# Root sums of groups 4 and 6 on GpSimd instead of VectorE in an eight-core decoder layer

## The chip, the cores and the metric

One Trainium2 chip; the same program runs on 8 cores, core b on sequence b of a batch of eight. The metric is the device time in microseconds of the slowest core, and the number that stands for a kernel is the median of its runs.

## The reference, cut to what matters

One decoder layer on x of 256 tokens by 256 features: `x += attn(norm(x))`, then a cross-attention on a context of 77 tokens, then a quantised feed-forward with a convolution. The change lies in the first part, a self-attention whose weights come from a hyperbolic distance:

```python
diff_sq = maximum(q_norm_sq + k_norm_sq - 2.0 * qk, 0.0)
denom = maximum((1.0 - q_norm_sq) * (1.0 - k_norm_sq), 1e-06)
cosh_arg = maximum(1.0 + 2.0 * diff_sq / denom, 1.0)
distance = arccosh(cosh_arg)
attn = softmax(-distance, axis=-1)
out = einsum('bhnm,bhmd->bhnd', attn, v)
```

With u = diff_sq / denom, exp(-distance) is a power of a sum of two roots. The kernel has two forms of it: (sqrt(u) + sqrt(u + 1)) to the power -2, and, with one root only, 1 / (1 + 2 (u + sqrt(u (u + 1)))).

## The kernel before, in words

Work goes in groups of 4 heads (16 heads make `NG` = 4 groups) by one half of the query tokens (128 of 256): groups m = 0 to 3 are the first half, m = 4 to 7 the second. One group is a tile of 128 partitions by 1024 float32 (`U[:, m]`, `S[:, m]`, `R1[:, m]`, all in SBUF). It passes through these steps:

- TensorE computes distances and inverse denominators into PSUM (`pe_group`, L343).
- VectorE makes u from them: L589 and L599, or L595 for groups 0 and 1. These read one operand from PSUM.
- For groups 4 to 7 (`ONE_ROOT`) VectorE also makes u (u + 1) in `dve_x`, L606, whose two inputs both lie in SBUF; groups 4 to 6 in one run of three, group 7 later.
- ScalarE takes the roots (`act_root`, L879 for groups 4 to 7; L882 and L883 for groups 0 to 3) and counts `s_made` up by one for each group.
- The root sum, `add_roots`, L979: U = S + R1 for groups 0 to 3, on GpSimd (`POOL_SUMS`); U = U + S for groups 4 to 7, on VectorE (`DVE_SUMS`, which is all that is not in `POOL_SUMS`). Both inputs and the output lie in SBUF.
- ScalarE takes the logarithm of two groups at a time (`act_ln`, L892) and the exponential (`act_weights`, L896): of groups 4 and 5 in one instruction, of 6 and 7 in one each. Between the roots of groups 4 to 7 and their logarithm it loads another table (L1082).
- TensorE multiplies the weights by V (`pe_pv`, L363, 16 matmuls for a group).

Each engine runs its program strictly in the order in which it is written; semaphores are all that joins them. Around the change the order is this. VectorE: u of group 7, two tiny ones, `dve_x` of group 7, `dve_ot(0)` (L620, a copy out of PSUM of the first half's attention output), sums of groups 4 and 5, `dve_z(0)` (L626 and L628, it normalises that output), sum of group 6, `dve_zT(0)` (L638, copy of its transpose), sum of group 7, then the wait for the output projection of the first half (`y_full`) and its statistics (L226, L232, L234), `dve_x1b`, and `dve_normalise` (L249), which needs the power that GpSimd makes in `pool_rstd` (L244). TensorE: `pe_kv`, `pe_ob(0)` (L371), a residual (L381), three filler matmuls (`pe_warm`, L262), `pe_zT(0)` (L255), three more, `pe_y(0)` (L386), residual, two fillers, `pe_pv` of group 4, `pe_exT(0)` (L255), `pe_pv` of group 5, `pe_qx(0)` (L418), `pe_pv` of groups 6 and 7, then the cross-attention's scores (L431), which VectorE reads for its maxima (L652). GpSimd: the sums of groups 0 to 3, `pool_rstd` of the second norm, and after it the rounding of the feed-forward's weights (L829) and its taps (L987).

Of the kernel before, what the change touches and what calls it, by code (L numbers as in the profile page):

```python
# [40 lines left out]
NG = NH // G  # L41
# [8 lines left out]
ROUND = 12582912.0  # L50
ONE_ROOT = (4, 5, 6, 7)
ACT_RELU = (0, 1)
POOL_SUMS = (0, 1, 2, 3)
IN_B = (1, 3, 5)
CONV_PAIRS = (0, 1)
SILU_ORDER = (0, 2, 3, 1)
# [6 lines left out]
def layer(nc, x, ctxT, wqk, wv, wo, xwq, xbqk, xwkv, xbv, xwo, xbo, w1, cw, cb, w2, ident_d, parity_d, out):  # L63
    with ExitStack() as stack:
# [6 lines left out]
        def sem(name):  # L71
            return stack.enter_context(nc.semaphore(name))
# [53 lines left out]
        def late(first, n, form="p c -> p c", **sizes):  # L126
# [62 lines left out]
        s_made, sum_made, last_sum_made, ln_made, w_made = (  # L189
            sem(s) for s in ("s_made", "sum_made", "last_sum_made", "ln_made", "w_made"))  # L190
# [503 lines left out]
        def dve_centre_x(v, tt):  # L694

            n = norms["B"]
            dve_stats(v, "B", tt)
            v.wait_ge(n["stats"], tt + 1)
            v.bn_aggr(n["mv"][:, tt, :], n["st"][:, tt, :]).then_inc(n["moments"], 1)
            v.wait_ge(n["moments"], tt + 1)  # L700
            v.tensor_scalar(XN[:, tt, :], X[:, tt, :], n["mv"][:, tt, 0:1], None, ALU.subtract).then_inc(n["xn"], 1)  # L701

        def dve_vareps_x(v):
            n = norms["B"]
            v.tensor_scalar(n["ve"][:, :], n["mv"][:, :, 1], EPS, None, ALU.add).then_inc(n["vareps"], TT)
# [96 lines left out]
        def pool_abs(g, i, n):  # L802

            g.wait_ge(wst_in[i], 16)
            half = S[:, NG + 2 * i + n, :]
            part = Wst[:, i, n * FH:(n + 1) * FH]
            g.tensor_scalar(half, part, 0.0, -2.0, ALU.min, ALU.mult).then_inc(abs_step, 1)  # L807
            g.wait_ge(abs_step, 1)
            g.tensor_tensor(half, half, part, ALU.add).then_inc(abs_step, 1)  # L809
            for step, size in enumerate((FH // 2, FH // 4, FH // 8)):  # L810
                g.wait_ge(abs_step, step + 2)
                g.tensor_tensor(half[:, 0:size], half[:, 0:size], half[:, size:2 * size], ALU.add).then_inc(abs_step, 1)  # L812
# [71 lines left out]

        def act_ln(a, m, n):

            if m in POOL_SUMS:
                a.wait_ge(sum_made, POOL_SUMS.index(m + n - 1) + 1)
            else:
                a.wait_ge(last_sum_made, DVE_SUMS.index(m + n - 1) + 1)  # L890
            bias, scale = (1.0, 2.0) if m in ONE_ROOT else (0.0, 1.0)
            a.activation(S[:, m:m + n, :], U[:, m:m + n, :], ACT.Ln, bias=bias, scale=scale).then_inc(ln_made, n)  # L892

# [82 lines left out]
        def add_roots(e, m, made):  # L976
            e.wait_ge(s_made, m + 1)
            a, b = (U, S) if m in ONE_ROOT else (S, R1)
            e.tensor_tensor(U[:, m, :], a[:, m, :], b[:, m, :], ALU.add).then_inc(made, 1)  # L979
# [13 lines left out]
        block = stack.enter_context(nc.Block())  # L993
        DVE_SUMS = [m for m in range(GROUPS) if m not in POOL_SUMS]
        halves = range(TT)
# [4 lines left out]
        @block.sync  # L1000
        def _(sp):
            sp.dma_start(X[:, :, :], x_v).then_inc(x_in, 16)
            for k in range(DK):
                sp.dma_start(Wqk[:, k, :], wqk[k * P:(k + 1) * P, :]).then_inc(wqk_in[k], 16)
            sp.dma_start(Wv[:, :, :], wv.rearrange("(k p) o -> p k o", p=P)).then_inc(wv_in, 16)
            sp.dma_start(Wst[:, 0, :].rearrange("p (k o) -> p k o", k=DK), w1.rearrange("(k p) o -> p k o", p=P)).then_inc(wst_in[0], 16)
            sp.dma_start(Wst[:, 1, :].rearrange("p (k o) -> p k o", k=NC), w2.rearrange("(k p) o -> p k o", p=P)).then_inc(wst_in[1], 16)
            for dst, src in ((CT[:, :, :], ctxT.rearrange("b (k p) s -> p (b k) s", p=P)),
                             (XWkv[:, :, :], xwkv.rearrange("(k p) o -> p k o", p=P)),
                             (bqk[:, :, :], xbqk), (bv[:, :], xbv.partition_broadcast(NS)), (parity[:, :], parity_d)):  # L1010
                sp.dma_start(dst, src).then_inc(ctx_in, 16)
            for dst, src in ((Wo[:, :, :], wo.rearrange("(k p) o -> p k o", p=P)),
                             (XWq[:, :, :], xwq.rearrange("(k p) o -> p k o", p=P)),
                             (XWo[:, :, :], xwo.rearrange("(k p) o -> p k o", p=P)),
                             (bo[:, :], xbo.partition_broadcast(P)), (CW[:, :, :], cw), (CB[:, :], cb)):
                sp.dma_start(dst, src).then_inc(late_in, 16)
            out_half(sp, 0)
            sp.wait_ge(out_done, 16 * TT)

        @block.gpsimd  # L1020
        def _(g):
# [16 lines left out]
            pool_abs(g, 1, 0)  # L1038
            for m in POOL_SUMS:
                add_roots(g, m, sum_made)  # L1040
# [77 lines left out]
        @block.vector  # L1118
        def _(v):
            v.wait_ge(x_in, 16)  # L1120
            for tt in halves:
                dve_centre_x(v, tt)
            dve_vareps_x(v)
            for tt in halves:
                dve_sum(v, tt)
                dve_norms(v, tt)
            dve_eT(v, 1)
            dve_eT(v, 2)
            dve_eT(v, 4)
            dve_v(v)  # L1130
            dve_wsum(v, 1, 1)
            dve_u(v, 0)
            for m in range(1, GROUPS - 1):
                if m not in ACT_RELU:
                    dve_recip(v, m)
                dve_u(v, m)
            dve_abs(v, 1, 0)
            for m in ONE_ROOT[:-1]:
                dve_x(v, m)
            dve_recip(v, GROUPS - 1)  # L1140
            dve_u(v, GROUPS - 1)
            dve_wmean(v)
            dve_x(v, GROUPS - 1)
            dve_ot(v, 0)
            add_roots(v, NG, last_sum_made)
            add_roots(v, NG + 1, last_sum_made)
            dve_z(v, 0)
            add_roots(v, NG + 2, last_sum_made)
            dve_zT(v, 0)
            add_roots(v, NG + 3, last_sum_made)  # L1150
            v.wait_ge(y_full, 1)
            dve_moments(v, "E", (0,))
            dve_x1b(v, 0)
            dve_normalise(v, "E", 0)
            dve_exT(v, 0)
            dve_kv(v)
            dve_qx(v, 0)
            dve_max(v, 0, 0)
            dve_max(v, 0, 1)
            dve_z(v, 1)  # L1160
            dve_less_max(v, 0, 0)
            dve_zT(v, 1)
            dve_less_max(v, 0, 1)
            dve_max(v, 0, 2)
            dve_less_max(v, 0, 2)
            v.wait_ge(y_full, TT)
            dve_moments(v, "E", (1,))
            dve_x1b(v, 1)
            dve_max(v, 0, 3)
            dve_normalise(v, "E", 1)  # L1170
            dve_less_max(v, 0, 3)
            dve_exT(v, 1)
            for n in range(2):
                dve_wcut(v, 0, n)
            dve_qx(v, 1)
            dve_wcut(v, 1, 0)
            dve_softmax(v, 1)
            dve_wcut(v, 1, 1)
            for b in range(0, NG, 2):
                dve_pT(v, 1, b)  # L1180
            dve_xo(v, 0)
            dve_edges(v)
            dve_xo(v, 1)
            for i in range(2):
                dve_zx(v, i)
            dve_zxT(v)
            v.wait_ge(yx_full, 1)
            dve_stats(v, "F", 0)
            dve_variance(v, "F", (0,))
            v.wait_ge(yx_full, TT)  # L1190
            dve_stats(v, "F", 1)
            dve_variance(v, "F", (1,))
            dve_absmax(v, 0)
            dve_largest(v, 0)
            dve_largest_recip(v, 0)
            dve_absmax(v, 1)
            dve_quant_scale(v, 0)
            dve_largest(v, 1)
            dve_largest_recip(v, 1)
            dve_quant_scale(v, 1)  # L1200
            dve_quant(v, 1)
            dve_unscale(v)
            for i in range(NC // 2):
                dve_h(v, i)
            for i in DVE_PAIRS:
                dve_taps(v, i)
            for i in SILU_ORDER:
                dve_hm(v, i)
            dve_quant2(v)
            v.wait_ge(zr_full, 1)  # L1210
            scale_y(v, 0, pB[1][:, 0:T], yz_made)
            dve_zq(v, 0)
            scale_y(v, ACT_ZQ, pB[1][:, 0:T], yz_made)
            scale_y(v, 2, pB[1][:, 0:T], yz_made)
            dve_zq(v, 2)
            dve_zq(v, 1)
            for tt in halves:
                dve_out(v, tt)
# [119 lines left out]
```

## Time and profile before

| what | value |
|---|---|
| median of 3 runs | 102.29 us (102.04 to 102.89) |
| the profiled execution | 102.32 us |
| span of its slowest core, core 2 | 100.3 us |
| spans of the 8 cores | 98.5 to 100.3 us |
| busy: TensorE, VectorE, ScalarE, GpSimd | 76.3, 74.6, 61.7, 36.2 us |

The profile is one execution. Its own time is 2.0 us longer than the span of its slowest core, from first to last instruction. An idle time in square brackets stands in front of the first instruction of its row, with the engine, tile and line that ended it.

### The profile page before, as it was taken

The numbers are of one execution on the slowest core, as the hardware profiler recorded it, in microseconds if no ns is written. First come the engines' busy times: TensorE is split into PE (matmuls) and PEld (weight loads), VectorE is DVE, ScalarE is ACT, GpSimd is POOL, SyncE is SP. The second block draws the span as 40 slices with busy tenths as digits, with TensorE's granted clock in tenths as the row PEclk, the third lists the DMA queues.
The fourth block names the chain that finished last, engine by engine and source line by source line (L and its number), as shares of the span: only waits on it lengthen the run. The fifth ranks groups of instructions, "written<-read, shape, count | busy, mean of one in ns | idle before, by whom it ended". The sixth has DMA issues, their size and how long they took to land.

```text
span 100.3 us, 1908 instructions; the slowest of 8 cores (98.5 to 100.3 us)
## 1 busy us (share of the span) xinstructions
PE 76.3 (76%) x752; PEld 56.4 (56%) x752; DVE 74.6 (74%) x167; ACT 61.7 (62%) x83; POOL 36.2 (36%) x36
## 2 busy tenths in 40 slices
PE   0099989949688179995879588899779499997650
PEld 0053458849577079862448375776547178874240
DVE  0430685995999999999967788989565839976950
ACT  5030688689689999999996227427517654850430
POOL 7151001999999900000089912003911200000500
PEclk9999999975555555699999976999999999999998
DMA  1999999850000000000000000000000000000003
GB/s 48 224 194 287 374 270 217 229 90 0 0 7 0 0 3 7 0 0 0 0 3 7 0 0 0 0 0 7 0 0 0 0 0 0 0 0 7 0 0 105
DMA packets 4752, 5.21 MB, mean 52 GB/s; under 512 B 1083, under 2 KB 3976, under 8 KB 4744
## 3 DMA queue, kind: packets, MB, share of 16 engines
q1 hardware_dynamic: 4456, 4.90, 18.9%
q10 hardware_dynamic: 288, 0.20, 0.6%
q8 instruction: 6, 0.10, 0.4%
q14 instruction: 2, 0.02, 0.1%
HBM read 4.83 MB, written 0.26 MB: 51 GB/s over the span
## 4 chain that ended last, share of the span: by engine, by line
PE 26%; POOL 18%; issue 17%; DVE 15%; DMA 14%; ACT 4%; SPq 2%; DVEq 1%; POOLq 0%
DMA Wst<-in_w 14%; POOL U L979 9%; PE pB L522 5%; POOL S L807 4%; DVE MX L652 3%; POOL S L812 2%; POOL S L809 2%; PE pB L418 2%; PE pB L255 2%; PE pA L474 2%; PE pA L507 2%; DVE S L774 2%; PE pA L438 2%; PE pB L363 2%; PE pA L431 2%
## 5 line engine op out<-in xcount | busy, mean ns | idle before, releaser
L343 PE MATMUL pA<-QKT 20*128 20x128 f32 x80 | 5.7, 424 | 5.2 <-DVE U L599 3.9
L979 POOL TENSOR_TENSOR U<-S,R 128x1024 f32<-128x1024 f32 x4 | 9.3, 2370 | 0.0
L343 PEld LDWEIGHTS pA<-QKT 20*128 20x128 f32 x80 | 4.3, 290 | 6.5 <-DVE U L599 4.8
L896 ACT ACTIVATE U<-S 128x2048 f32<-128x2048 f32 (+1 forms) x5 | 7.7, 1567 | 0.3
L892 ACT ACTIVATE S<-U 128x2048 f32<-128x2048 f32 x4 | 7.6, 1902 | 0.2 <-DVE U L979 0.2
L244 POOL TENSOR_TENSOR Ers<-Eve,minus_half 128x1 f32<-128x1 f32 x2 | 1.1, 556 | 17.8 <-DVE Eve L234 17.8
L255 PE MATMUL pB<-ident,XN 128*128 128x128 f32 x8 | 2.4, 402 | 6.3 <-DVE XN L701 5.2
L807 POOL TENSOR_SCALAR S<-Wst 128x1024 f32<-128x1024 f32 x1 | 3.6, 3635 | 9.2 <-DMA Wst<-in_w 9.2
L774 POOL TENSOR_TENSOR S<-S,E 128x512 f32<-128x512 f32 x1 | 1.4, 1372 | 15.1 <-ACT E L949 15.1
L841 POOL TENSOR_SCALAR W<-Wst 128x2048 bf16<-128x2048 f32 x2 | 3.8, 1900 | 8.3 <-DVE Wst L835 8.3
L901 ACT ACTIVATE R<-R 128x308 f32<-128x308 f32 x8 | 3.5, 456 | 4.8 <-DVE R L657 4.8
L273 PE MATMUL pB<-Wqk,XNT 128*128 128x512 f32 x8 | 5.9, 903 | 0.0
L363 PE MATMUL pB<-U,V 128*32 128x128 f32 x128 | 5.8, 336 | 0.0
L589 DVE TENSOR_SCALAR U<-pA 128x1024 f32<-128x1024 f32 x4 | 4.9, 1218 | 1.2 <-PE pA L343 1.2
L438 PE MATMUL pA<-ident,R 128*77 128x128 f32 x32 | 5.5, 316 | 0.2
L909 ACT ACTIVATE PXT<-pA 77x512 f32<-77x512 f32 x6 | 3.5, 590 | 3.4 <-PE pA L438 3.4
L522 PE MATMUL pB<-U,S 128*128 128x256 f32 x24 | 5.5, 379 | 0.0
L438 PEld LDWEIGHTS pA<-ident,R 128*77 128x77 f32 x32 | 4.4, 174 | 1.5 <-ACT R L901 1.3
L255 PEld LDWEIGHTS pB<-ident,XN 128*128 128x128 f32 x8 | 1.1, 188 | 7.4 <-issue 5.0
L554 DVE TENSOR_REDUCE NRM<-R 128x32 f32<-128x512 f32 x2 | 1.4, 686 | 5.1 <-ACT R L851 5.1
L882 ACT ACTIVATE S<-U 128x1024 f32<-128x1024 f32 x4 | 4.2, 1052 | 1.4 <-DVE U L599 1.3
L363 PEld LDWEIGHTS pB<-U,V 128*32 128x32 f32 x128 | 4.6, 133 | 0.9 <-ACT U L896 0.4
(180 smaller groups left out, 224.9 us busy)
## 6 DMA issues: line engine op xcount, KB each, us to landing
Wst<-in_w SPq DMA_DIRECT2D x2, 1024.0 KB, 12.3
Wqk<-in_wqk SPq DMA_DIRECT2D x2, 256.0 KB, 4.8
XWkv<-in_xwkv SPq DMA_DIRECT2D x1, 512.0 KB
X<-in_x SPq DMA_DIRECT2D x1, 256.0 KB, 3.1
Wv<-in_wv SPq DMA_DIRECT2D x1, 256.0 KB, 6.8
Wo<-in_wo SPq DMA_DIRECT2D x1, 256.0 KB, 6.1
XWq<-in_xwq SPq DMA_DIRECT2D x1, 256.0 KB, 6.4
XWo<-in_xwo SPq DMA_DIRECT2D x1, 256.0 KB, 7.0
```

The costliest lines, as they stand in the source:

```text
L255: last = pe.transpose(bank[:, k * P:(k + 1) * P], src[:, tt, k * P:(k + 1) * P], ident[:, :])
L273: last = pe.matmul(pB[2 + tt][:, :], XNT[:, k, tt * P:(tt + 1) * P], Wqk[:, k, :], start=(k == 0), stop=(k == DK - 1))
L343: last = pe.matmul(banks[:, i, o:o + P], left[rows, kt * P:(kt + 1) * P], QKT[rows, c, 1, qh * P:(qh + 1) * P], start=True, stop=True)
L363: last = pe.matmul(pB[0][ROW * i:ROW * (i + 1), g * P:(g + 1) * P], V[:, kt, G * g + i, :], w[:, i, kt, :], start=(kt == 0), stop=(kt == T ...
L438: last = pe.transpose(pA[0:NS, b, j * P:(j + 1) * P], PX[:, tt, G * b + j, :], ident[:, :])
L522: last = pe.matmul(conv_bank(c), TAP[:, k, 2 * CONV_PAIRS.index(i) + c % 2, :], HC[:, c, k:k + T], start=(k == 0), stop=(k == TAPS - 1))
L589: v.tensor_scalar(group_of(U, m), inverses(m), RMAX, -2.0, ALU.min, ALU.mult).then_inc(rm_made, 1)
L807: g.tensor_scalar(half, part, 0.0, -2.0, ALU.min, ALU.mult).then_inc(abs_step, 1)
L882: a.activation(S[:, m, :], U[:, m, :], ACT.Sqrt)
L892: a.activation(S[:, m:m + n, :], U[:, m:m + n, :], ACT.Ln, bias=bias, scale=scale).then_inc(ln_made, n)
L896: a.activation(U[:, m:m + n, :], S[:, m:m + n, :], ACT.Exp, scale=-1.0 if m in ONE_ROOT else -2.0).then_inc(w_made, n)
L979: e.tensor_tensor(U[:, m, :], a[:, m, :], b[:, m, :], ALU.add).then_inc(made, 1)
```

## The change

It puts groups 4 and 6 into `POOL_SUMS`, takes their two sums out of VectorE's program, and lets `act_ln` wait for the sum of each of its groups, since the two may now come from different engines.

```diff
-POOL_SUMS = (0, 1, 2, 3)
+POOL_SUMS = (0, 1, 2, 3, 4, 6)
...
         def act_ln(a, m, n):
 
-            if m in POOL_SUMS:
-                a.wait_ge(sum_made, POOL_SUMS.index(m + n - 1) + 1)
-            else:
-                a.wait_ge(last_sum_made, DVE_SUMS.index(m + n - 1) + 1)
+            for j in range(m, m + n):
+                if j in POOL_SUMS:
+                    a.wait_ge(sum_made, POOL_SUMS.index(j) + 1)
+                else:
+                    a.wait_ge(last_sum_made, DVE_SUMS.index(j) + 1)
...
             dve_ot(v, 0)
-            add_roots(v, NG, last_sum_made)
             add_roots(v, NG + 1, last_sum_made)
             dve_z(v, 0)
-            add_roots(v, NG + 2, last_sum_made)
             dve_zT(v, 0)
             add_roots(v, NG + 3, last_sum_made)
```

On VectorE, from the multiplication of group 7 (L606) to the statistics of the second norm (L226); the sums are L979 before and L980 in the changed file:

```order
 L606 SCALAR_TENSOR_TENSOR S<-U 128x1024 [waits w_abs,u_made]
 L620 COPY OT<-pB 128x512 [waits pv_full]
-L979 TENSOR_TENSOR U<-U,S 128x1024 [waits s_made] x2
+L980 TENSOR_TENSOR U<-U,S 128x1024 [waits s_made]
 L626 RECIPROCAL RZ<-pB 128x16 [waits ob_full]
 L628 TENSOR_TENSOR Z<-pB,RZ 128x256 [waits rz_made]
-L979 TENSOR_TENSOR U<-U,S 128x1024 [waits s_made]
 L638 COPY ZT<-pB 128x256 [waits zT_full]
-L979 TENSOR_TENSOR U<-U,S 128x1024 [waits s_made]
+L980 TENSOR_TENSOR U<-U,S 128x1024 [waits s_made]
 L226 BN_STATS Est<-pA 128x6 [waits y_full]
```

One of two sums ahead of the normalisation (L626, L628) is gone, and the one between it and the copy of the transpose (L638).

On GpSimd, from the last halving sums of the weight means (L812) to the rounding of the feed-forward's weights (L829):

```order
 L812 TENSOR_TENSOR S<-S 128x256 [waits abs_step]
 L812 TENSOR_TENSOR S<-S 128x128 [waits abs_step]
-L979 TENSOR_TENSOR U<-S,R 128x1024 [waits s_made] x4
+L980 TENSOR_TENSOR U<-S,R 128x1024 [waits s_made] x4
+L980 TENSOR_TENSOR U<-U,S 128x1024 [waits s_made] x2
 L244 TENSOR_TENSOR Ers<-Eve,minus_half 128x1 [waits E_vareps]
 L829 TENSOR_SCALAR Wst<-Wst,wrec 128x2048 [waits w_rec,last_sum_made]
```

The two sums stand behind the four of the first half and ahead of the power of the second norm (L244).

## Rows read from the trace of the kernel before

**Rows 1.** The view of the cores, the slowest one: span and mean granted TensorE clock.

```profile
core 2: 100.3 us, clock 0.878
```

**Rows 2.** The chain that ended last, core 2: start us, us, what.

```profile
35.19 15.20 issue
...
53.73 1.05 PE pB L363 x32
```

**Rows 3.** Timeline of ScalarE, core 2: start us, us, engine, line, operation, tiles, count.

```profile
40.93 3.90 ACT L879 ACTIVATE S<-S 128x1024 f32<-128x1024 f32 x4
44.84 1.28 ACT L1082 ACT_TABLE_LOAD   x1
46.28 1.91 ACT L892 ACTIVATE S<-U 128x2048 f32<-128x2048 f32 x1 [0.15 <-DVE U L979]
...
52.02 2.00 ACT L896 ACTIVATE U<-S 128x1024 f32<-128x1024 f32 x2
```

**Rows 4.** Timeline of VectorE, core 2.

```profile
42.09 1.22 DVE L606 SCALAR_TENSOR_TENSOR S<-U 128x1024 f32<-128x1024 f32 x1
43.23 0.68 DVE L620 COPY OT<-pB 128x512 f32<-128x512 f32 x1
43.83 2.35 DVE L979 TENSOR_TENSOR U<-U,S 128x1024 f32<-128x1024 f32 x2
...
46.39 0.42 DVE L628 TENSOR_TENSOR Z<-pB,RZ 128x256 f32<-128x256 f32 x1
46.73 1.22 DVE L979 TENSOR_TENSOR U<-U,S 128x1024 f32<-128x1024 f32 x1
47.86 0.42 DVE L638 COPY ZT<-pB 128x256 f32<-128x256 f32 x1
48.19 1.22 DVE L979 TENSOR_TENSOR U<-U,S 128x1024 f32<-128x1024 f32 x1
49.50 0.43 DVE L226 BATCH_NORM_STATS2 Est<-pA 128x6 f32<-128x256 f32 x1
...
51.02 0.54 DVE L249 TENSOR_SCALAR XN<-pA,Emv,Ers 128x256 f32<-128x256 f32 x1 [0.35 <-POOL Ers L244]
```

**Rows 5.** Timeline of TensorE, core 2.

```profile
46.87 0.44 PE L255 MATMUL pB<-ident,Z 128*128 128x128 f32 x2 [1.16 <-DVE Z L628]
...
48.33 1.13 PE L386 MATMUL pA<-Wo,ZT 128*128 128x256 f32 x4 [0.38 <-DVE ZT L638]
```

**Rows 6.** Single lines, core 2: duration ns min/median/max, first and last start.

```profile
L979 POOL TENSOR_TENSOR U<-S,R x4: 2365/2370/2376, 25.8 to 32.8; 128x1024 f32<-128x1024 f32 x4
L606 DVE SCALAR_TENSOR_TENSOR S<-U x4: 1218/1221/1226, 36.0 to 42.1; 128x1024 f32<-128x1024 f32 x4
L879 ACT ACTIVATE S<-S x4: 1037/1041/1057, 40.9 to 43.8; 128x1024 f32<-128x1024 f32 x4
```

**Rows 7.** Timeline of core 5 about 34 us.

```profile
32.43 2.36 POOL L979 TENSOR_TENSOR U<-S,R 128x1024 f32<-128x1024 f32 x1
34.36 1.52 DVE L606 SCALAR_TENSOR_TENSOR S<-U 128x1024 f32<-128x1024 f32 x1
34.88 1.91 ACT L892 ACTIVATE S<-U 128x2048 f32<-128x2048 f32 x1 [0.73 <-POOL U L979]
```

**Rows 8.** Timeline of core 0 about 34 us.

```profile
32.45 2.37 POOL L979 TENSOR_TENSOR U<-S,R 128x1024 f32<-128x1024 f32 x1
34.45 1.45 DVE L606 SCALAR_TENSOR_TENSOR S<-U 128x1024 f32<-128x1024 f32 x1
```

**Rows 9.** Timeline of core 2 about 93 us, ScalarE releasing GpSimd.

```profile
93.30 0.38 ACT L949 ACTIVATE E<-pB 128x256 f32<-128x256 f32 x1 [3.35 <-PE pB L485]
...
93.76 1.37 POOL L774 TENSOR_TENSOR S<-S,E 128x512 f32<-128x512 f32 x1 [15.11 <-ACT E L949]
```

**Rows 10.** Timeline of core 5 about 40 us.

```profile
40.11 3.90 ACT L879 ACTIVATE S<-S 128x1024 f32<-128x1024 f32 x4
...
40.72 1.22 DVE L606 SCALAR_TENSOR_TENSOR S<-U 128x1024 f32<-128x1024 f32 x1
```

## The prediction

> **What bounds the kernel now.** I read the view of the cores first: the slowest is core 2 [rows 1], and its span is the one to explain. The chain of waits comes next. Its piece from 35.19 to 50.39 is "issue", for which it names no releaser [rows 2]; so this stretch, in which the change lies, has to be read from the timelines, engine by engine. ScalarE is nearly unbroken there: four roots from 40.93, a table load that ends at 44.84 + 1.28 = 46.12, then the logarithm of groups 4 and 5 at 46.28, held 0.15 us by the sum of group 5 [rows 3]. The last exponentials end at 54.02, and the chain has 32 matmuls of L363 (groups 6 and 7) until 53.73 + 1.05 = 54.78 [rows 2, 3]. So two strands meet at 54.8: ScalarE's, with the weights, and VectorE's, which goes sum, normalisation, sum, copy, sum, statistics at 49.50, normalisation at 51.02 [rows 4], and from there through TensorE's order. TensorE waits 1.16 us for L628 and 0.38 for L638 [rows 5]: the sums that the change takes out stand in front of exactly these.
>
> **What is removed and what is added.** VectorE loses two sums, 1.2 us each [rows 4]. GpSimd gains two of 2.37 us [rows 6]; its next work is the power of the second norm, which needs the statistics of 49.50, so the length alone costs nothing. The question is what else the two engines do to each other. Of the multiplications L606, which read both inputs from SBUF, those of core 2 take 1218 to 1226 ns [rows 6], all with GpSimd idle. On core 5 the first one starts at 34.36, while GpSimd's last sum runs from 32.43 to 34.79, and takes 1.52 us: it ends at 35.88, 1.09 us after GpSimd's sum [rows 7]. On core 0 the same: GpSimd ends at 34.82, the multiplication at 35.90, 1.08 us later [rows 8]. Two cores, two different overlaps, one rule: VectorE stood still until GpSimd was done, then needed 1.09. The steps L589 and L599, which run beside GpSimd's sums all the time, have an operand in PSUM and are no witnesses.
>
> The Trainium skill says this outright (SBUF — State Buffer, "Who interferes with whom"): a VectorE instruction with two SBUF inputs contends with a GpSimd instruction that reads SBUF, and whichever issued first has the port for its whole length. The trace agrees, by the rows of cores 5 and 0 just named; without that rule the sum would be the 102.0 of the last rival below, with it the one that follows.
>
> Before the change no root sum of GpSimd stands where VectorE has such an instruction, but for that brush at 34 us. After it there are four that can collide: on GpSimd the sums of groups 4 and 6, on VectorE the multiplication of group 7 (42.09) and the sums of groups 5 and 7.
>
> **Who is first.** The root of group 4 ends at 40.93 + 1.04 = 41.97 [rows 3, 6]. From ScalarE to GpSimd a release takes 93.76 - (93.30 + 0.38) = 0.08 [rows 9]. So GpSimd starts the sum of group 4 at 42.05, and VectorE its multiplication at 42.09 [rows 4]: GpSimd is ahead by 0.04 us. That is little, and I take it as the likelier order, not as certain. On core 5 the multiplication starts at 40.72 and the root of group 4 ends only at 41.15 [rows 10]: there VectorE is first. But the time is that of the slowest core, which is core 2.
>
> **The sum, core 2, GpSimd first.** Step by step:
> - GpSimd's sum of group 4: 42.05 to 44.42.
> - Multiplication of group 7, held: ends 44.42 + 1.09 = 45.51; before it was 42.09 + 1.22 = 43.31. That is +2.2 us, and ScalarE is behind it.
> - Root of group 7: 0.09 for the release (core 5: 34.79 to 34.88 [rows 7]) and 1.04, ends 46.64. Table load 1.28: 47.94 instead of 46.12.
> - GpSimd's sum of group 6 is ready at 44.42 but comes behind the waiting multiplication: 45.5 to 47.85.
> - VectorE copies OT out of PSUM (0.68 [rows 4], one SBUF side only, not held), then its sum of group 5 is held until 47.85 and ends at 48.94. Logarithm at 49.03 instead of 46.28: +2.75.
> - VectorE's strand: behind that sum L626 and L628, which before took from the end of the sums at 46.18 to 46.81, 0.63 [rows 4]; now they end at 49.57. Then the transpose and copy L638, which took until 48.28, 1.47 later, with a sum between them; without it about 1.0, 50.6. The sum of group 7 meets no GpSimd sum any more and ends at 51.8, statistics about 52.1 instead of 49.50: +2.6. Both strands are late by nearly the same, and the later one, the logarithm's, keeps its distance to 54.78.
> - The logarithm itself had 0.15 us of slack over the table load, and the last exponentials 54.78 - 54.02 = 0.76 to the end of the matmuls of group 7, of which these need half of 1.05: about 0.2 us of give. I take +2.65 to +2.75 at 54.8, and +2.7 in the sum. All that follows the cross-attention's scores is a chain of VectorE, TensorE and ScalarE in turn and gives nothing back.
>
> Against the profiled execution's own 102.32 that is 105.0; it lies 0.03 over the median of the runs, so no correction. What I cost at nothing: the second wait in the logarithm (its other sum is always done first), the rounding of the weights behind the sums on GpSimd (it starts at the second norm's power as before, and moves with it), and the two released VectorE slots, which are swallowed by the holds. TensorE stands idle about 2.5 us more before 50; its granted clock, a mean of 0.878 on this core [rows 1], may be lower for a time after it, which is why the range is open upwards.
>
> **Rivals.**
> - *VectorE first on the late cores too.* For it: the distance is 0.04 us only, and a start in the profile is not the moment in which the port is taken: VectorE's steps start before the one ahead has ended, L620 at 43.23 with L606 running until 43.31 [rows 4]. Then the multiplication ends at 43.31 as before, and GpSimd's sum of group 4 is the one that waits, to 45.65. The sum of group 5 follows it, ends 46.74, logarithm 46.83, +0.55. GpSimd's sum of group 6 runs 46.7 to 49.1, VectorE's of group 7 wants to start at 48.2, is held and ends at 50.2; statistics 50.2 instead of 49.50, +0.7. VectorE's strand sets it: 102.32 + 0.7 = 103.0.
> - *GpSimd keeps the port over both sums.* For it: its four sums stand at 25.8 to 32.8 [rows 6], 2.33 apart at 2.37 long, so the next begins before the one ahead has ended and may pass the waiting multiplication. Then that ends at 44.42 + 2.33 + 1.09 = 47.84, its root at 48.97, the table load at 50.25, logarithm 50.3: +4.0, 106.3. Against it: VectorE has waited longer.
> - *No hold: the other side.* Were the long multiplications of cores 5 and 0 something else, VectorE would gain. The statistics would come at about 48.1, the logarithm would start at 46.13 with the table load, and ScalarE would be the bound: last exponential at 53.87, group 7's matmuls 0.55 more, 54.42 instead of 54.78. That is -0.35, 102.0, not slower: a seventh of the 2.4 us that the two removed sums take. The turning point is ScalarE's own strand, the 0.15 us that the logarithm waits now and the 0.2 of give behind the exponentials: more than these the change cannot bring, and less than these is lost only by a hold. Against it: two cores with the same 1.09 behind GpSimd's end.
>
> **How the numbers follow.** GpSimd first, 105.0: 0.47. VectorE first, 103.0: 0.30. GpSimd keeps the port, 106.3: 0.12. No hold, 102.0: 0.09. Something else: 0.02. The range goes from 102.7, just under the second case, to 106.2: left out are the case without a hold and most of the third, under 0.2 together. The likeliest case's own range is 104.3 to 105.8 (other cores as slowest, the clock). About 1% (1.0 us) is what a measurement of this kernel can tell from no change. Slower by over 1%, above 103.3: the first and third case and a third of the second, which may be up to 0.3 worse by the clock, 0.47 + 0.12 + 0.10 = 0.69, and a bit of the unnamed, 0.70. Within 1%: the rest of the second and the case without a hold, 0.28. Faster by over 1%: no mechanism above gives it, 0.02.
>
> **What would show it.** Right: on the slowest core the multiplication of group 7 takes 3.4 us instead of 1.22, ending 1.09 behind GpSimd's sum; the sum of group 5 takes some 2.9; the logarithm starts about 49.0; GpSimd's sum of group 6 is itself long or late. Wrong in the order: the multiplication is 1.22 and GpSimd's first new sum 3.5. Wrong in the mechanism: all four are 1.22 and 2.37 long while they overlap, and the logarithm starts right behind the table load. Cores like core 5, where VectorE is first, should be late by far less than core 2 within the same run; if all cores are late by the same, the order is not what decides.

## The result and the profile after

The changed kernel takes 104.84 us (median of 4 runs, 103.29 to 105.02) against 102.17 us of the kernel before, measured beside it: a ratio of 1.0179, interval 1.0099 to 1.0259. Measured again later (e9), it was 1.0236, 1.0180 to 1.0292. Medians and ranges are of all runs. Some executions on these chips are some per cent longer whatever the kernel (one of e10 far more, 358.56 us), and the ratios leave out every one that may be of this kind, here also the profiled one and that of 105.02 us, so that the first ratio rests on the two of 103.29 and 104.78 us.

The profile is of an execution of 104.90 us. Its slowest core is core 3. From the timeline of that core (start us, us, engine, line, operation, tiles, count):

```profile
41.85 2.95 ACT L879 ACTIVATE S<-S 128x1024 f32<-128x1024 f32 x3
...
43.01 3.41 DVE L606 SCALAR_TENSOR_TENSOR S<-U 128x1024 f32<-128x1024 f32 x1
...
46.46 1.06 ACT L879 ACTIVATE S<-S 128x1024 f32<-128x1024 f32 x1 [1.65 <-DVE S L606]
46.95 2.77 DVE L980 TENSOR_TENSOR U<-U,S 128x1024 f32<-128x1024 f32 x1
...
49.84 1.91 ACT L893 ACTIVATE S<-U 128x2048 f32<-128x2048 f32 x1 [1.02 <-DVE U L980]
...
52.53 0.43 DVE L226 BATCH_NORM_STATS2 Est<-pA 128x6 f32<-128x256 f32 x1
```

GpSimd's two sums one by one, same core:

```profile
42.99 2.35 POOL L980 TENSOR_TENSOR U<-U,S 128x1024 f32<-128x1024 f32 x1 [8.33 <-ACT S L879]
45.30 3.34 POOL L980 TENSOR_TENSOR U<-U,S 128x1024 f32<-128x1024 f32 x1
```

Read them as a chain of four instructions that take turns. GpSimd starts its sum of group 4 at 42.99. The multiplication of group 7 starts 0.02 us later and takes 3.41 instead of 1.22 [rows 4]: it ends at 46.42, 1.08 behind GpSimd's 45.34. GpSimd's next sum starts at 45.30, takes 3.34 instead of 2.37 [rows 6], since the multiplication runs until 46.42, and ends at 48.64. VectorE's sum of group 5 takes 2.77 and ends at 49.72, again 1.08 behind. Behind this ladder ScalarE stands idle 1.65 us for the last root and 1.02 for the logarithm, where it had waited 0.15 [rows 3].

To compare cores that reach this point at different times, I count from the start of the first root, L879. Before, on core 2, the logarithm came 46.28 - 40.93 = 5.35 us after it [rows 3]; now, on core 3, 49.84 - 41.85 = 7.99: +2.64. The statistics came 49.50 - 40.93 = 8.57 after it [rows 3, 4], now 10.68: +2.11. So ScalarE's strand is the later one.

Not all cores do this. The view of the cores, and core 4 of the same execution:

```profile
core 3: 103.1 us, clock 0.901
core 4: 98.9 us, clock 0.896
```

```profile
40.42 3.90 ACT L879 ACTIVATE S<-S 128x1024 f32<-128x1024 f32 x4
41.01 1.22 DVE L606 SCALAR_TENSOR_TENSOR S<-U 128x1024 f32<-128x1024 f32 x1
41.56 6.21 POOL L980 TENSOR_TENSOR U<-U,S 128x1024 f32<-128x1024 f32 x2 [6.47 <-ACT S L879]
42.76 2.79 DVE L980 TENSOR_TENSOR U<-U,S 128x1024 f32<-128x1024 f32 x1
45.66 1.91 ACT L893 ACTIVATE S<-U 128x2048 f32<-128x2048 f32 x1
```

Here VectorE is first, by 0.55 us. The multiplication takes 1.22 and the first wait is GpSimd's. VectorE's sum of group 5 is still held, 2.79, but this begins earlier, and the logarithm starts at 5.24 behind the first root, as early as the table load lets it. Core 4 needs 98.9 - 40.42 = 58.5 us from the first root to its end, core 3 needs 61.3. Six of the eight cores are of the kind of core 3, two (4 and 6) of the kind of core 4.

### The profile page after: what moved, and what is told of

Same layout as the page of the kernel before. It is cut to its first block, busy times and chain, and to the rows that moved or that the text cites. A ratio compares the mean times of both kernels' runs of the same rounds, so it can differ in the third digit from the quotient of the medians.

```text
span 103.1 us, 1908 instructions; the slowest of 8 cores (98.6 to 103.1 us)
## 1 busy us (share of the span) xinstructions
PE 75.8 (74%) x752; PEld 55.5 (54%) x752; DVE 76.2 (74%) x165; ACT 61.8 (60%) x83; POOL 41.8 (41%) x38
## 4 chain that ended last, share of the span: by engine, by line
DVE 43%; PE 34%; ACT 11%; issue 5%; DMA 3%; DVEq 1%; ACTq 0%
DVE U L599 7%; DVE U L589 7%; PE pB L273 6%; DVE S L606 6%; PE pB L522 5%; ACT S L893 4%; DMA X<-in_x 3%; DVE MX L652 3%; PE pA L343 3%; PE pB L314 3%; DVE U L980 3%; ACT U L897 3%; PE pB L255 2%; DVE R L657 2%; PE pA L474 2%
## 5 line engine op out<-in xcount | busy, mean ns | idle before, releaser
L980 POOL TENSOR_TENSOR U<-S,R 128x1024 f32<-128x1024 f32 x4 | 9.3, 2360 | 0.0
L980 POOL TENSOR_TENSOR U<-U,S 128x1024 f32<-128x1024 f32 x2 | 5.7, 2845 | 8.3 <-ACT S L879 8.3
L606 DVE SCALAR_TENSOR_TENSOR S<-U 128x1024 f32<-128x1024 f32 x4 | 6.9, 1768 | 0.1
L879 ACT ACTIVATE S<-S 128x1024 f32<-128x1024 f32 x4 | 4.0, 1049 | 1.7 <-DVE S L606 1.7
L652 DVE TENSOR_REDUCE MX<-pA 128x4 f32<-128x308 f32 x8 | 3.6, 472 | 1.9 <-PE pA L431 1.9
```

What stands on the lines that cost most here:

```text
L606: v.scalar_tensor_tensor(out=S[:, m, :], in0=U[:, m, :], scalar=1.0, in1=U[:, m, :], op0=ALU.add, op1=ALU.mult).then_inc(u_x, 1)
L652: v.tensor_reduce(MX[:, tt, G * b:G * (b + 1)], s, AX.X, ALU.max).then_inc(mx_made, 1)
```

## The experiments

All edits are made to the changed kernel.

**e1 and e7: the order.** GpSimd's first new sum waits until the multiplication of group 7 is done.

```diff
             for m in POOL_SUMS:
+                if m == NG:
+                    g.wait_ge(u_x, len(ONE_ROOT))
                 add_roots(g, m, sum_made)
```

> GpSimd's sum of group 4 waits for the multiplication of group 7 (u_x at 4), so VectorE is first on every core. Port theory: the multiplication takes 1.22 us on all 8 cores, GpSimd's sum of group 4 starts right behind it, the sum of group 5 is held and takes 2.8 to 2.9, the logarithm of groups 4 and 5 is 0.5 late against the kernel before, time 102.7 to 103.1. Rival (the order does not decide; what costs is that a 2.37 us sum feeds the logarithm and shares the memory): about as slow as the changed kernel, 104.5 to 105.

Timeline of VectorE, GpSimd and ScalarE, core 4, the longest of that execution:

```profile
42.57 1.22 DVE L606 SCALAR_TENSOR_TENSOR S<-U 128x1024 f32<-128x1024 f32 x1
44.31 3.00 DVE L980 TENSOR_TENSOR U<-U,S 128x1024 f32<-128x1024 f32 x1
...
43.87 2.35 POOL L980 TENSOR_TENSOR U<-U,S 128x1024 f32<-128x1024 f32 x1 [8.80 <-DVE S L606]
...
47.42 1.91 ACT L893 ACTIVATE S<-U 128x2048 f32<-128x2048 f32 x1 [0.81 <-DVE U L980]
```

The multiplication takes 1.22 on all eight cores, and the sum of group 5 is the one that is held, 3.00. The logarithm is 47.42 - 41.41 = 6.01 behind this core's first root (41.41), +0.66 where the changed kernel has +2.64. It gave a single time that can be compared, 103.46 us where 102.7 to 103.1 were expected, so it ran again:

> The kernel of e1 once more, for its time, since its first comparison had one quiet run only (103.46). From the trace of e1 (logarithm 0.5 to 0.8 late, statistics 0.7) 102.7 to 103.3 against 102.2 to 102.5 of the kernel before, a ratio of 1.004 to 1.010; at 1.018 or more the order would not matter.

Ratio 1.0108, interval 1.0036 to 1.0179: a little over what was expected, and about half of the changed kernel's loss. The interval reaches up to the changed kernel's first ratio, so the traces have to help: in e1 no core needs more than 60.2 us from its first root to the end, where the held cores of the changed kernel need 61.2 or more. A wait that was added took a loss away. What is left goes along with the holds that remain, 3.00 for the sum of group 5 and up to 1.81 for that of group 7; that these are all of it is not shown.

**e2: work without reads.** Each of the two sums on GpSimd becomes two fills of the same tile, with a semaphore of their own between them; the two sums are left out.

```diff
             for m in POOL_SUMS:
-                add_roots(g, m, sum_made)
+                if m in ONE_ROOT:
+                    g.wait_ge(s_made, m + 1)
+                    g.memset(U[:, m, :], 1.0).then_inc(fill_step, 1)
+                    g.wait_ge(fill_step, m // 2 - 1)
+                    g.memset(U[:, m, :], 1.0).then_inc(sum_made, 1)
+                else:
+                    add_roots(g, m, sum_made)
```

> GpSimd's two new sums are each replaced by two fills of the same tile (1.9 us in all, same wait ahead, same release behind); the sums of groups 4 and 6 are left out. A fill reads nothing from SBUF. Port theory (reads meet reads): every multiplication and sum of VectorE takes 1.22 us though GpSimd is busy beside it; the logarithm starts right behind the table load, 102.0 plus or minus 0.3. Rival (any work of GpSimd on SBUF holds VectorE): the multiplication of group 7 takes until GpSimd's fills are done, about 3.0 us, and the time is 104 or more.

Timeline of core 3:

```profile
42.02 0.95 POOL L1043 MEMSET U<- 128x1024 f32 x1 [7.62 <-ACT S L879]
42.07 1.22 DVE L606 SCALAR_TENSOR_TENSOR S<-U 128x1024 f32<-128x1024 f32 x1
...
43.81 1.22 DVE L980 TENSOR_TENSOR U<-U,S 128x1024 f32<-128x1024 f32 x1
43.92 0.95 POOL L1043 MEMSET U<- 128x1024 f32 x1
...
46.12 1.91 ACT L893 ACTIVATE S<-U 128x2048 f32<-128x2048 f32 x1
```

GpSimd is first here too, by 0.05, and busy beside both steps of VectorE; neither is longer by anything, and the logarithm starts with the table load. Ratio 0.9982, interval 0.9915 to 1.0049, no difference. So it is not that GpSimd works on SBUF, but that it reads. The Trainium skill has just this distinction (SBUF — State Buffer, "Who interferes with whom"): contention with a GpSimd instruction that reads SBUF, not with one that only writes it. This run agrees with it, 1.22 us beside fills, 3.41 beside a sum.

**e3: group 4 alone.**

```diff
-POOL_SUMS = (0, 1, 2, 3, 4, 6)
+POOL_SUMS = (0, 1, 2, 3, 4)
...
             dve_z(v, 0)
+            add_roots(v, NG + 2, last_sum_made)
             dve_zT(v, 0)
```

> Only group 4 goes to GpSimd, group 6 stays on VectorE. Port theory: where GpSimd is first the multiplication of group 7 still takes 3.4 us (+2.2), root and table load follow 1.8 late, but the sum of group 5 takes 1.22 since no GpSimd sum follows; logarithm 1.8 late, time 103.6 to 104.1, two thirds of the loss. Rival (the loss is the sum of two equal sums): half of the loss, 103.5, with both VectorE steps stretched a little.

Timeline of core 2:

```profile
40.98 2.36 POOL L980 TENSOR_TENSOR U<-U,S 128x1024 f32<-128x1024 f32 x1 [7.06 <-ACT S L879]
41.01 3.42 DVE L606 SCALAR_TENSOR_TENSOR S<-U 128x1024 f32<-128x1024 f32 x1
...
44.95 1.21 DVE L980 TENSOR_TENSOR U<-U,S 128x1024 f32<-128x1024 f32 x1
...
46.83 1.91 ACT L893 ACTIVATE S<-U 128x2048 f32<-128x2048 f32 x1
```

The first hold is there in full and the second is gone: the sum of group 5 takes 1.21. The logarithm comes 46.83 - 39.85 = 6.98 behind this core's first root (39.85), +1.63. The ratio is 1.0118, interval 1.0066 to 1.0169, a little under what I expected (103.6 to 104.1 us, 1.014 to 1.019 of 102.2), which the interval reaches into. The statistics are 1.06 late, 9.63 behind the first root.

**e4: group 6 alone.**

```diff
-POOL_SUMS = (0, 1, 2, 3, 4, 6)
+POOL_SUMS = (0, 1, 2, 3, 6)
...
             dve_ot(v, 0)
+            add_roots(v, NG, last_sum_made)
             add_roots(v, NG + 1, last_sum_made)
```

> Only group 6 goes to GpSimd, group 4 stays on VectorE. Port theory: the multiplication of group 7 takes 1.22. The sum of group 4 starts 0.1 to 0.2 ahead of GpSimd's and takes 1.22; then GpSimd's waiting sum of group 6 gets the port and the sum of group 5 is held: 3.4 us, logarithm 2.2 late, 104.4. If instead VectorE keeps the port over its two sums in a row, GpSimd's sum is the one held (3.5 to 4.6), the logarithm is not late and the time 102.2 to 102.6.

Timeline of core 4:

```profile
42.80 1.21 DVE L980 TENSOR_TENSOR U<-U,S 128x1024 f32<-128x1024 f32 x1
42.93 3.29 POOL L980 TENSOR_TENSOR U<-U,S 128x1024 f32<-128x1024 f32 x1 [9.07 <-ACT S L879]
43.94 3.37 DVE L980 TENSOR_TENSOR U<-U,S 128x1024 f32<-128x1024 f32 x1
...
47.42 1.91 ACT L893 ACTIVATE S<-U 128x2048 f32<-128x2048 f32 x1 [2.32 <-DVE U L980]
```

VectorE has two sums in a row and is first with the first of them, by 0.13 us. GpSimd's sum waits for it and then goes ahead of VectorE's second, which takes 3.37 and ends 1.09 behind GpSimd's 46.22. Here too the engine that waits gets the port next, in front of the one that has just had it. ScalarE pays 2.32 us for it, and the logarithm is 7.52 behind the first root (39.90), +2.17, where 2.2 was expected. The time is another matter: a single one can be compared, 105.64 us, and it is over the 104.4 expected and over the changed kernel. Two sums of VectorE stand ahead of the normalisation (L628) again, and one of them is held. On core 1 TensorE waits 3.30 us for it, its clock is 1.2 GHz from 49 to 52 us, and L386 takes 1.65 instead of 1.13; the statistics come 11.5 behind the first root, +2.9. So group 6 alone costs more than both groups, by this one run.

**e5: one operand in PSUM.** The multiplication of group 7 is replaced by a step that reads distances from PSUM.

```diff
-            dve_x(v, GROUPS - 1)
+            v.wait_ge(u_made, GROUPS)
+            v.scalar_tensor_tensor(out=group_of(S, GROUPS - 1), in0=distances(GROUPS - 1), scalar=-1.0, in1=group_of(U, GROUPS - 1),
+                                   op0=ALU.mult, op1=ALU.max).then_inc(u_x, 1)
```

TensorE's residual (L381) also waits for it, since it overwrites that bank. The product u (u + 1) of group 7 is left out.

> The changed kernel, but VectorE's multiplication of group 7 is replaced by one step of the same length and shape with one operand in PSUM and one in SBUF (max(-distance, u)); u (u + 1) of group 7 is left out, all waits stay. Port theory: this step takes 1.22 us though GpSimd's sum of group 4 runs beside it; roots and table load are on time. The sum of group 5 is still held, until GpSimd's sum of group 4 ends, 1.6 to 1.9 us; logarithm at most 0.15 us behind the table load; GpSimd's sum of group 6 then holds the sum of group 7. Time 101.9 to 102.6. Rival (two engines on one tile row, whatever the operands): the step takes 3.4 us as in the changed kernel, time 104.8.

Timeline of VectorE, GpSimd and ScalarE, core 4; L1145 is the new step:

```profile
41.04 1.20 DVE L1145 SCALAR_TENSOR_TENSOR S<-pA,U 128x1024 f32<-128x1024 f32 x1
42.76 1.72 DVE L980 TENSOR_TENSOR U<-U,S 128x1024 f32<-128x1024 f32 x1
...
41.02 5.67 POOL L980 TENSOR_TENSOR U<-U,S 128x1024 f32<-128x1024 f32 x2 [7.52 <-ACT S L879]
```

GpSimd starts 0.02 us ahead, exactly as in the changed kernel, and the step takes 1.20. Shape, output and length are those of the multiplication; one of its inputs has moved to PSUM, and with that the operation is another. The ratio is 0.9928, interval 0.9875 to 0.9982, a little better than expected: without the first hold the change is a gain.

**e6: group 7 on GpSimd, late.**

```diff
-POOL_SUMS = (0, 1, 2, 3, 4, 6)
+POOL_SUMS = (0, 1, 2, 3, 7)
...
             for m in POOL_SUMS:
+                if m == NG + 3:
+                    g.wait_ge(last_sum_made, len(DVE_SUMS))
                 add_roots(g, m, sum_made)
```

The sums of groups 4 to 6 go back to their places on VectorE, that of group 7 leaves it.

> Another sum goes to GpSimd: that of group 7 alone, behind a wait until VectorE's three sums are done; 4, 5 and 6 stay on VectorE. No instruction with two SBUF inputs is left on VectorE while it runs. Port theory: all steps of VectorE 1.22 us, GpSimd's sum 2.37; the logarithm of groups 6 and 7 starts 0.3 to 0.4 late since the sum ends at 50.4, statistics unchanged: 102.2 to 102.6, no difference to before that can be measured. Rival (GpSimd is simply too slow for a sum on ScalarE's strand): 1.2 us or more late, 103.5.

Timeline of core 4:

```profile
48.76 2.36 POOL L980 TENSOR_TENSOR U<-U,S 128x1024 f32<-128x1024 f32 x1 [14.27 <-DVE U L980]
...
51.23 1.92 ACT L893 ACTIVATE S<-U 128x2048 f32<-128x2048 f32 x1 [0.28 <-POOL U L980]
```

No hold anywhere, 0.28 us of wait for ScalarE, as expected. But a single time can be compared, 103.4 us, 0.8 over the range expected. The eight cores of that execution need 59.0 to 59.8 us from the first root to the end, those of the kernel before 58.6 to 59.9, and core 4, its slowest, has its first root at 41.67 already. So the trace shows no loss here, but what this version is worth stays open.

**e8, e10 and e11: a root by way of PSUM.** From e5 follows a version that leaves nothing out: the gate of e1, and the root of group 5 goes to two PSUM banks that are free then, so that VectorE's sum of group 5 has one SBUF input.

```diff
+        def root_of(m):
+            return flat(pA[:, 1:3, :]) if m == NG + 1 else S[:, m, :]
...
                 a.wait_ge(u_x, ONE_ROOT.index(m) + 1)
-                a.activation(S[:, m, :], S[:, m, :], ACT.Sqrt).then_inc(s_made, 1)
+                if m == NG + 1:
+                    a.wait_ge(u_made, GROUPS)
+                a.activation(root_of(m), S[:, m, :], ACT.Sqrt).then_inc(s_made, 1)
...
-            a, b = (U, S) if m in ONE_ROOT else (S, R1)
-            e.tensor_tensor(U[:, m, :], a[:, m, :], b[:, m, :], ALU.add).then_inc(made, 1)
+            a, b = (U[:, m, :], root_of(m)) if m in ONE_ROOT else (S[:, m, :], R1[:, m, :])
+            e.tensor_tensor(U[:, m, :], a, b, ALU.add).then_inc(made, 1)
```

> The kernel of e1 (GpSimd's sum of group 4 behind the multiplication of group 7), and ScalarE writes the root of group 5 into two free PSUM banks, from where VectorE's sum of group 5 reads it: one SBUF input, nothing left out of the computation. Port theory: multiplication and sum of group 5 both 1.22 us beside a busy GpSimd; GpSimd's two sums 2.37 each without a pause; logarithm at most 0.1 us behind the table load; only the sum of group 7 may be held for a few tenths; statistics 0.2 to 0.8 earlier than in the kernel before. Time 101.5 to 102.0, ratio to before 0.993 to 0.999. Rival (the gain of e5 came from what it left out): ratio 1.00 or more, like e1.

The lines of L985, the sums, on core 1 (duration ns min/median/max, first and last start):

```profile
L985 POOL TENSOR_TENSOR U<-U,S x2: 2358/2361/2364, 43.3 to 45.6; 128x1024 f32<-128x1024 f32 x2
L985 DVE TENSOR_TENSOR U<-U,pA x1: 1211/1211/1211, 43.7 to 43.7; 128x1024 f32<-128x1024 f32 x1
L985 DVE TENSOR_TENSOR U<-U,S x1: 2619/2619/2619, 46.4 to 46.4; 128x1024 f32<-128x1024 f32 x1
```

The ports behave as expected: GpSimd's sums have no pause, the sum with the PSUM input takes 1.21 beside them. The sum of group 7 is held for 1.4 us, more than the few tenths I had put down, but the statistics are early all the same. And yet the ratio is 1.0104, interval 1.0065 to 1.0143, the number that the rival had. TensorE's timeline of the same core shows where it is lost, and under it its granted clock (us from to; busy, instructions; clock):

```profile
47.98 0.59 PE L262 MATMUL pA<-ident_b 128*128 128x512 bf16 x2
50.14 0.67 PE L363 MATMUL pB<-U,V 128*32 128x128 f32 x16 [1.56 <-ACT U L902]
...
52.35 2.08 PE L418 MATMUL pB<-EXNT,XWq 128*128 128x128 f32 x8
```

```profile
48.00:50.00 2.00, 0.58 (x3) 1.00 0.00 0
...
52.00:54.00 2.00, 2.00 (x15) 0.50 0.00 0
```

The earlier statistics have TensorE finished with the projection at 48.6, and it waits for the weights until 50.1. After this idle time its clock goes from 2.4 to 1.2 GHz, and eight matmuls take 2.08 us, where they take 1.16 at the full clock. Of the eight cores six have such slow ones (not half of them, as the expectation for e10 has it). The slowest core of this execution, core 5, is not among them: its clock was low earlier, from 44 to 48 us, and once more from 81 to 85. So I filled the gap:

```diff
             pe_residual(pe, y_bank(1), X, 1)
-            pe_warm(pe, 2, pA[:, 3, :], ident_b)
+            pe_warm(pe, 7, pA[:, 3, :], ident_b)
             pe_pv(pe, NG)
```

> The kernel of e8 with seven instead of two filler matmuls ahead of the multiplication by V of group 4, where TensorE stood idle for 1.6 us (48.6 to 50.1 on core 1 of e8) and its granted clock then fell to 0.5 for some 3 us on half of the cores. Clock theory: with 0.5 us of that gap left no core's clock falls between 49 and 55 us, the matmuls of L418 take 1.16 us for 8 on every core (2.08 on core 1 of e8), and the time is 101.6 to 102.1, ratio to before 0.993 to 0.999. Rival (e8 is slow for another reason, such as its extra waits): ratio 1.008 or more, as e8.

> The kernel of e8 unchanged, on the same chip as e10. Clock theory: ratio 1.005 to 1.015 as before, and cores whose clock falls about 50 us are 0.8 to 1.2 us longer than those where it does not, for the same start of the roots.

TensorE of e10, core 1, and its clock:

```profile
48.31 1.67 PE L262 MATMUL pA<-ident_b 128*128 128x512 bf16 x7
50.47 0.67 PE L363 MATMUL pB<-U,V 128*32 128x128 f32 x16 [0.48 <-ACT U L902]
...
52.38 1.16 PE L418 MATMUL pB<-EXNT,XWq 128*128 128x128 f32 x8
```

```profile
52.00:54.00 2.00, 2.00 (x40) 1.00 0.00 0
```

With the filler the clock stays full at this place on all eight cores (no matmul of L418 over 377 ns, where e8 and e11 have ones of 579 to 583 on six and seven cores). In e11 these seven cores need 59.6 to 60.1 us from the first root to the end, the eighth 58.6: 1.1 to 1.5 us, a little more than the 0.8 to 1.2 expected.

The fall is not gone from the kernel. On four cores of e10 (1, 4, 5 and 6) the clock is 1.2 GHz some 7 us later, between 57 and 63 us, where the kernel before has its fall on four cores too. There it costs less. Counted from the first root, the second half's L418 starts at 21.28 on cores 0 and 3 of e10, whose clock does not fall, at 21.8 to 22.0 on these four, and at 22.2 to 22.5 on the seven of e11.

e10 has a ratio of 0.9937, interval 0.9900 to 0.9975; e11, without the filler and on the same chip, 1.0114, 1.0069 to 1.0158. Five matmuls whose result nobody reads are worth 1.8%. e10 beats both kernels, the one before by 0.6% and the changed one by 2.4 to 2.9%, by its two ratios.

**e9: the changed kernel again.**

> The changed kernel itself, once more and on the same chip as e8. Port theory: on every core where GpSimd's sum of group 4 starts before VectorE's multiplication of group 7 the latter takes 3.4 us, and 1.22 where it starts after it; spans of the first kind of core are 2 us or more longer for the same start of the roots; time 103.3 to 105.0, ratio 1.014 to 1.024.

It gave the ratio 1.0236 quoted above. Of its cores, five have GpSimd first and need 61.2 to 61.4 us from the first root to the end, three have VectorE first and need 58.8 to 59.9. A close pair with the two outcomes, cores 0 and 1:

```profile
40.86 1.22 DVE L606 SCALAR_TENSOR_TENSOR S<-U 128x1024 f32<-128x1024 f32 x1
40.87 3.43 POOL L980 TENSOR_TENSOR U<-U,S 128x1024 f32<-128x1024 f32 x1 [6.47 <-ACT S L879]
```

```profile
41.20 2.35 POOL L980 TENSOR_TENSOR U<-U,S 128x1024 f32<-128x1024 f32 x1 [7.20 <-ACT S L879]
41.22 3.42 DVE L606 SCALAR_TENSOR_TENSOR S<-U 128x1024 f32<-128x1024 f32 x1
```

## Why the prediction was right, and where not

- *The hold.* The 1.09 us behind GpSimd's end, read from two brushes at 34 us [rows 7, 8], came back as 1.08 in the changed kernel; e2 and e5 show what it hangs on, reads on both sides.
- *Who is first.* I had GpSimd ahead by 0.04, "the likelier order, not certain". It is ahead by 0.02 to 0.03 on the held cores, by 0.01 on core 3 of e9, and core 0 of e9 shows the other outcome at 0.01. So which way the slowest core goes was no more certain than I had put it. The order held for six cores of eight, where in the trace of before four had been late enough for it (2, 3, 4 and 6): whether a core is early or late by then is not a property of the core. In e7, with the order forced, the loss is 1.1%, where the rival had 0.7%.
- *The ladder.* Root, table load, second hold: logarithm +2.64 against +2.75 forecast, the multiplication 3.41 against 3.4, the sum of group 5 2.77 against 2.9. Taken apart, e3 gives +1.63 for the first step against 1.8.
- *Both strands late by nearly the same.* This step was mis-sized: the statistics are 2.11 late, not 2.6. Half of the error is my own reading: I put 0.3 us between the end of the sum of group 7 and the statistics, where rows 4 have 49.50 - (48.19 + 1.22) = 0.09 and the changed kernel has 0.08. The rest is small change along the ladder, 0.14 of it by the end of the sum of group 5. It cost nothing, as ScalarE's strand ends last.
- *"All that follows is a chain and gives nothing back."* From the first root to the end core 2 took 100.3 - 40.93 = 59.4 before, core 3 takes 61.3: +1.9, not +2.7. Up to the cross-attention's scores the forecast was good. Kernel before, core 2, and changed kernel, core 3, the scores (L431) and the second half's L418:

```profile
54.71 0.88 PE L431 MATMUL pA<-KX,QX 32*128 32x154 f32 x16
...
62.80 1.16 PE L418 MATMUL pB<-EXNT,XWq 128*128 128x128 f32 x8
```

```profile
58.24 0.83 PE L431 MATMUL pA<-KX,QX 32*128 32x154 f32 x16
...
65.78 1.16 PE L418 MATMUL pB<-EXNT,XWq 128*128 128x128 f32 x8
```

The scores start at 54.71 - 40.93 = 13.78 and 58.24 - 41.85 = 16.39 behind the first root, +2.61; L418 at 21.87 and 23.93, +2.06. What lies between lost 0.55 of the delay, and that is the clock. A window of each, same cores, same place of the program:

```profile
60.00:62.00 2.00, 1.57 (x8) 0.50 0.00 0
```

```profile
61.00:63.00 2.00, 1.48 (x10) 1.00 0.00 0
```

Before, TensorE falls to the lower clock there on this core and three others; after, on none of the held ones. Core 4 of the kernel before stays at the full clock there. Its scores start 13.78 behind the first root too, its L418 at 61.41 - 40.08 = 21.33, against which the held core is 2.60 late:

```profile
61.41 1.16 PE L418 MATMUL pB<-EXNT,XWq 128*128 128x128 f32 x8
```

So the chain as such gives nothing back, as I had it; the term that failed is the clock. I had let it cost nothing or more after the longer idle time, and it gave 0.55 us back. Of the rest, 0.1 is in the +2.7 itself against +2.61, and some 0.2 lies behind the last instruction that is issued: from L418 to it both cores take the same time. Why the clock stays up on the held cores I did not test.
- *The slowest core.* The forecast met the time, 105.0 against 104.84, since another term was off the other way: core 3 reached the first root at 41.85, 0.9 later than core 2 before, for which the sum has no term. Two errors of 0.8 and 0.9 cancel in the sum. That the total came out within 0.2 us is luck; the ladder is not.
- *The rivals.* That GpSimd keeps the port over two sums is refuted: in the changed kernel and in e4 the engines alternate, each time. That there is no hold is refuted by e5 against the changed kernel, the same 0.02 us between the starts and 1.20 against 3.41 us. What it said the change would give without the hold, -0.35 us or 0.3%, lies inside the interval of e5, a gain of 0.2 to 1.25%, and inside that of e2, where no hold is left.

## What to carry to other kernels

Before a step moves to GpSimd, list what VectorE runs beside it, and mark those with both inputs in SBUF: the price is not GpSimd's length but the hold, and it falls on whichever came second. Where two such steps start within a tenth of a microsecond, fix the order with a wait, or give VectorE one of its inputs through PSUM. And when a strand gets faster, look at what TensorE does with the time: an idle gap of 1.6 us cost more clock than the strand had gained, and a few fillers gave it back.

## What the runs showed of the hardware

- The port is handed to the engine that waits, even when the other has its next instruction ready: the two alternate (3.41, 3.34, 2.77 us in the changed kernel; 1.21, 3.29, 3.37 in e4, where VectorE has two sums in a row).
- The starts in the profile order the two engines to 0.01 us: on all sixteen cores of the changed kernel's two profiles the one that starts first is not held. 40.86 against 40.87 on core 0 of e9 and GpSimd waits; 41.22 against 41.20 on core 1 and VectorE waits.
- The lower clock (1.2 instead of 2.4 GHz) costs 8 matmuls of L418 0.92 us (2.08 against 1.16, e8 and e10). Five fillers in a gap of 1.56 us kept it off that place on all eight cores, and on four of them it came some 7 us later.
- A multiplication that reads the same tile twice counts as two SBUF inputs (L606, 3.41 us).
